# A prologue in another order, filler matmuls, and a last tile by halves

**Trace summary.** The page is one execution under the profiler, slowest core; times in us unless marked ns, Lnnn a source line. Parts: engine busy times, 40 slices in busy tenths (PEclk is TensorE's granted clock), DMA queues, the critical chain, the costliest instruction groups (busy, mean ns, idle before and its releaser), DMA issues.

```text
span 1162.5 us, 18151 instructions; the slowest of 8 cores (1159.9 to 1162.5 us)
## 1 busy us (share of the span) xinstructions
PE 1123.5 (97%) x5128; PEld 511.4 (44%) x5232; DVE 875.9 (75%) x1388; ACT 716.9 (62%) x1080; POOL 351.1 (30%) x508
## 2 busy tenths in 40 slices
PE   3899899999999999999999999999999999999997
PEld 2444344444444444444444444444444444444443
DVE  5756889876667889886586788987756978898633
ACT  4826577784556467776456647777564655777821
POOL 3801474721011145540111116462001102646100
PEclk9999899999999999999999999999999999999999
DMA  9895410215331001112441202011434100101211
GB/s 210 126 168 82 73 37 1 38 37 163 109 91 37 2 19 19 23 33 73 127 156 26 37 1 37 2 37 37 136 100 128 28 10 1 37 1 38 55 55 73
DMA packets 106513, 71.56 MB, mean 62 GB/s; under 512 B 90928, under 2 KB 91056, under 8 KB 106416
## 3 DMA queue, kind: packets, MB, share of 16 engines
q1 hardware_dynamic: 98352, 55.71, 18.9%
q0 software_dynamic: 8064, 14.68, 8.4%
HBM read 46.26 MB, written 16.78 MB: 54 GB/s over the span
## 4 chain that ended last, share of the span: by engine, by line
PE 92%; DVE 3%; issue 2%; ACT 2%; DMA 1%; POOL 0%; SPq 0%; DVEq 0%; ACTq 0%; POOLq 0%
PE G L402 42%; PE G L415 19%; PE G L417 18%; PE G L472 4%; PE G L474 3%; PE G L437 2%; ACT X L838 1%; PE TD L472 1%; PE TD L474 1%; DVE X L567 1%; DVE S L684 1%; PE TD L501 1%; DMA R<-x 1%; PE TD L384 0%; ACT E L965 0%
## 5 line engine op out<-in xcount | busy, mean ns | idle before, releaser
L567 DVE SCALAR_TENSOR_TENSOR X<-zfm,small,X 128x512 bf16<-128x512 bf16 x448 | 323.8, 762 | 26.2 <-ACT X L838 26.2
L838 ACT ACTIVATE X<-zfm,sml_s 128x512 bf16<-128x512 bf16 x448 | 287.9, 710 | 1.9 <-PE G L402 1.7
L402 PE MATMUL G<-X,fwkt_s 128*128 128x512 bf16 x939 | 209.2, 379 | 1.1
L415 PE MATMUL G<-fwrt_s,X 128*128 128x512 bf16 x512 | 194.1, 379 | 1.2
L417 PE MATMUL G<-fwrt_s,X 128*128 128x512 bf16 x492 | 186.5, 379 | 0.0
L415 PE MATMUL G<-fwvt_s,E 128*128 128x512 bf16 x480 | 182.0, 379 | 0.9
L1030 POOL TENSOR_SCALAR small<-small 128x1 f32<-128x1 f32 x96 | 27.9, 290 | 501.4 <-DVE small L559 454.7
L417 PE MATMUL G<-fwvt_s,E 128*128 128x512 bf16 x462 | 175.1, 379 | 0.0
L589 DVE SCALAR_TENSOR_TENSOR E<-E,G 128x1024 f32<-128x1024 f32 x64 | 78.1, 1220 | 111.9 <-PE G L417 96.1
L879 ACT ACTIVATE E<-G 128x1024 f32<-128x1024 f32 x64 | 65.0, 1016 | 138.7 <-PE G L417 125.6
L774 ACT ACTIVATE ztm<-R,small 128x1024 bf16<-128x1024 f32 x96 | 117.7, 1233 | 47.3 <-POOL small L1036 46.1
(11 more groups left out here) (78 smaller groups left out, 1354.2 us busy)
## 6 DMA issues: line engine op xcount, KB each, us to landing
R<-x SPq DMA_DIRECT2D x32, 512.0 KB, 3.8
out<-R SPq DMA_DIRECT2D x32, 512.0 KB, 2.6
fwkt_s<-fwkt POOLq DMA_DIRECT2D x8, 256.0 KB, 10.8
fwrt_s<-fwrt POOLq DMA_DIRECT2D x8, 256.0 KB, 10.5
fwvt_s<-fwvt POOLq DMA_DIRECT2D x8, 256.0 KB, 19.4
wkt_s<-wkt POOLq DMA_DIRECT2D x8, 256.0 KB, 28.0
wvt_s<-wvt POOLq DMA_DIRECT2D x8, 256.0 KB, 36.8
wrt_s<-wrt POOLq DMA_DIRECT2D x8, 256.0 KB, 45.6
```

What stands on the lines that cost most here:

```text
L402: last = t_.matmul(bank(f), w3[name][:, j, 128 * cc:128 * (cc + 1)], x[:, cc, :], start=cc == 0, stop=cc == 7)
L415: t_.matmul(bank(f), a, w3[name][:, cc, 0:512], start=cc == 0, stop=cc == 7)
L567: v.scalar_tensor_tensor(x, z3[seq_of(p)][:, cc, LEAD - 1:LEAD + BLK - 1], omu_ap(p, m, cc), x, ALU.mult, ALU.add).then_inc(vX, 1)
L838: s_.activation(xslot(p, m)[:, cc, :], z3[seq_of(p)][:, cc, LEAD:LEAD + BLK], AF.Identity, scale=mu_ap(p, m, cc)).then_inc(aM, 1)
```

**Timings so far.**

| | before |
|---|---|
| median of 3 runs | 1163.86 us (1163.52 to 1164.29) |
| profiled execution: its time, its span | 1163.99 us, 1162.5 us |
| PE (TensorE matmul) busy | 1123.5 us, 97% |
| DVE (VectorE) busy | 875.9 us, 75% |
| ACT (ScalarE) busy | 716.9 us, 62% |
| POOL (GpSimd) busy | 351.1 us, 30% |
| share of PE in the chain that ended last | 92% |

**Task.**

```python
# x: (16, 2048, 1024) float32; _layernorm without weights; weights 1024 x 1024
x = x + 0.5 * ffn(_layernorm(x))
x = x + attn(_layernorm(x))
x = x + 0.5 * ffn(_layernorm(x))

def ffn(x):                      # x_prev: x moved down by one token
    xr = mu_r * x + (1.0 - mu_r) * x_prev
    xk = mu_k * x + (1.0 - mu_k) * x_prev
    r = sigmoid(xr @ W_r.T)
    return r * (square(relu(xk @ W_k.T)) @ W_v.T)

def attn(x):                     # 16 heads
    k, v, r = mix_k(x) @ Wk.T, mix_v(x) @ Wv.T, sigmoid(mix_r(x) @ Wr.T)
    # per head, over the tokens: num = sa + exp(u + k) v, den = sb + sum(exp(u + k)),
    # sa and sb decay by exp(-exp(time_decay)) and take up exp(k) v and sum(exp(k))
    return (r * num / den) @ Wo.T
```

**Change tried.** GpSimd asks for the first four pieces of `fwkt` in one go once the third token tile is in, instead of two after the first tile and two after the first rstd. TensorE gets one or two more matmuls behind each of the first four transpositions, on data and into a bank that nothing reads. The transpositions of phases 1 and 2, the statistics, norms and mixes around them and the tanh tiles of phase 1 change their places in the lists of TensorE, VectorE and ScalarE. The v tile of the last phase's last tile is computed in two halves of 512 columns, and gated, added and stored by halves.

```diff
@@ -441,8 +446,20 @@
                         mm.then_inc(sK, 1)
             for j in range(4, 8):
                 chunk(p, 0, "fwkt", j, f0 + j).then_inc(sK, 1)
-                if p == 0:
+                if p == 0 and j == 5:
+                    transposes(1, 0)
+                    transposes(1, 1)
+                elif p == 0 and j > 5:
                     transposes(1, j - 4)
+
+        def last_v_tile(f, c):
+            for h in range(2):
+                bank_free(f + h)
+                for cc in range(8):
+                    mm = t_.matmul(bank(f + h), ka(NPH - 1, cc)[:, c],
+                                   w3["fwvt"][:, cc, BLK * h:BLK * (h + 1)],
+                                   start=cc == 0, stop=cc == 7)
+                mm.then_inc((sVh, sV)[h], 1)
 
         def ffn_rest(p):
             fi = ffn_no(p)
@@ -454,14 +471,20 @@
                 if name[0] == "r":
                     token_tile(p, t, r_banks(p, t), lambda cc: x[:, cc, c],
                                "fwrt").then_inc(sR, 1)
-                    if p == 1 and t in (1, 2):
-                        transposes(2, 2 * t - 2)
-                        transposes(2, 2 * t - 1)
+                    if p == 1 and t == 0:
+                        transposes(2, 0)
+                        transposes(2, 1)
                 else:
                     if t == 0:
                         t_.wait_ge(vKa, 8 * fi + 8)
+                    if (p, t) == (NPH - 1, 3):
+                        last_v_tile(v_banks(p, t), c)
+                        continue
                     token_tile(p, t, v_banks(p, t), lambda cc: ka(p, cc)[:, c],
                                "fwvt").then_inc(sV, 1)
+                    if p == 1 and t == 0:
+                        transposes(2, 2)
+                        transposes(2, 3)
 
         def attn(p):
             f0, ai = rv_fill(p), attn_no(p)
@@ -516,9 +539,18 @@
                 last = o_pair(3, cc)
             last.then_inc(sO, 1)
 
+        def kept_busy(t):
+
+
+            t_.wait_ge(sLoad[0][0], 16)
+            for _ in range(2 if t == 3 else 1):
+                t_.matmul(bank(5), rtile(0, 0)[:, 0:128], rtile(0, 0)[:, 0:BLK],
+                          start=True, stop=True)
+
         t_.wait_ge(sIdb, 16)
         for t in range(4):
             transposes(0, t)
+            kept_busy(t)
         first_k_stage(0)
         first_k_stage(1)
         ffn_rest(0)
@@ -601,9 +633,10 @@
                 stats(0, t)
             for t in range(4):
                 evict_z(0, t)
+            stats(1, 0)
             for cc in range(8):
                 mix(0, 0, cc)
-            for t in range(4):
+            for t in range(1, 4):
                 stats(1, t)
             for t in range(4):
                 evict_z(1, t)
@@ -622,13 +655,14 @@
                 stats(2, t)
             for t in range(4):
                 gated_tile(1, t)
+                if t == 1 or t == 2:
+                    mix(2, 0, 4 * t - 4)
+                    mix(2, 0, 4 * t - 3)
                 residual(1, t)
-                if t == 2:
-                    for cc in range(4):
-                        mix(2, 0, cc)
+                if t == 1 or t == 2:
+                    mix(2, 0, 4 * t - 2)
+                    mix(2, 0, 4 * t - 1)
                 stats(3, t)
-            for cc in range(4, 8):
-                mix(2, 0, cc)
             for cc in range(4):
                 mix(2, 1, cc)
 
@@ -636,6 +670,25 @@
 
 
             return p == 2 or p > 2 and is_attn(p - 1)
+
+        def last_tile():
+
+            p, n = NPH - 1, 4 * ffn_no(NPH - 1) + 4
+            a, b = slice(0, BLK), slice(BLK, C)
+            y, r, vb = th(p, 3), rtile(p, 3), banks(v_banks(p, 3))
+            v.wait_ge(aTf, n)
+            v.wait_ge(sVh, 1)
+            v.scalar_tensor_tensor(y[:, a], y[:, a], 1.0, vb[:, a], ALU.add,
+                                   ALU.mult).then_inc(vUh, 1)
+            v.wait_ge(vUh, 1)
+            v.scalar_tensor_tensor(r[:, a], y[:, a], 0.25, r[:, a], ALU.mult,
+                                   ALU.add).then_inc(vRh, 1)
+            v.wait_ge(sV, n)
+            v.scalar_tensor_tensor(y[:, b], y[:, b], 1.0, vb[:, b], ALU.add,
+                                   ALU.mult).then_inc(vU, 1)
+            v.wait_ge(vU, n)
+            v.scalar_tensor_tensor(r[:, b], y[:, b], 0.25, r[:, b], ALU.mult,
+                                   ALU.add).then_inc(vR, 1)
 
         def ffn(p):
             q, nx = p + 1, p + 2
@@ -651,6 +704,9 @@
                 for cc in range(8):
                     mix(q, 0, cc)
             for t in range(4):
+                if (p, t) == (NPH - 1, 3):
+                    last_tile()
+                    continue
                 gated_tile(p, t)
                 mixes = ([(t // 2, 4 * (t % 2) + i) for i in range(4)]
                          if spread else [(1, 2 * t), (1, 2 * t + 1)])
@@ -905,23 +961,23 @@
                 mu_z(1, 1, j)
             for t in range(4):
                 tanh_tile(0, t)
-            tanh_tile(1, 0)
             norm(2, 0)
             norm(2, 1)
-            tanh_tile(1, 1)
+            tanh_tile(1, 0)
             column_before(2)
             evict_z(2, 0)
             norm(2, 2)
             evict_z(2, 1)
             norm(2, 3)
-            tanh_tile(1, 2)
             evict_z(2, 2)
             evict_z(2, 3)
+            tanh_tile(1, 1)
             for cc in range(4):
                 mu_z(2, 0, cc)
-            tanh_tile(1, 3)
+            tanh_tile(1, 2)
             for cc in range(4, 8):
                 mu_z(2, 0, cc)
+            tanh_tile(1, 3)
             for cc in range(8):
                 mu_z(2, 1, cc)
 
@@ -1045,11 +1101,10 @@
 
 
 
-        g.wait_ge(sLoad[0][0], 16)
-        weight("fwkt", 0, 2)
         g.wait_ge(sSml, 16)
         rstd(0, 0)
-        weight("fwkt", 2, 4)
+        g.wait_ge(sLoad[0][2], 16)
+        weight("fwkt", 0, 4)
         for t in range(1, 4):
             rstd(0, t)
         weight("fwkt", 4, 8)
@@ -1132,6 +1187,14 @@
         def stored(p, t):
 
             s, b = seq_of(p), block_of(p)
+            if (p, t) == (NPH - 1, 3):
+                y.wait_ge(vRh, 1)
+                y.dma_start(out_d[rows(p, t), 0:BLK],
+                            rtile(p, t)[:, 0:BLK]).then_inc(sSh, 16)
+                y.wait_ge(vR, 4 * p + t + 1)
+                y.dma_start(out_d[rows(p, t), BLK:C],
+                            rtile(p, t)[:, BLK:C]).then_inc(sStore[s][t], 16)
+                return
             y.wait_ge(vR, 4 * p + t + 1)
             y.dma_start(out_d[rows(p, t), :],
                         rtile(p, t)).then_inc(sStore[s][t], 16)
@@ -1154,6 +1217,7 @@
         for s in range(2):
             for t in range(4):
                 y.wait_ge(sStore[s][t], 16 * NBLK)
+        y.wait_ge(sSh, 16)
         y.nop()
 
     with nc.Block() as block:
```

More of the change, by code:

```diff
@@ L278, in _build_nc @@
     sTd = [sem("z_transposed_even"), sem("z_transposed_odd")]
+    sVh = sem("last_v_half")
+    vUh = sem("last_gated_half")
+    vRh = sem("last_residual_half")
+    sSh = sem("last_store_half")
     sK = sem("k_chunk")
```

**Forecast.** TensorE, busy for 97% of the span, was taken to bound the kernel. Gains of 1 (prologue) + 1.7 (phase 2) + 1.3 (end) = 4.0 us gave 1159.9 us, between 1156.0 and 1163.5 us 8 times in 10.

**After the run.** Change in run time: +0.43%.

| | before | after |
|---|---|---|
| median of 4 runs | 1163.74 us (1163.52 to 1164.29) | 1168.85 us (1168.73 to 1169.14) |
| ratio after to before | | 1.0043, 95% interval 1.003 to 1.0055 |
| profiled execution: its time, its span | 1163.99 us, 1162.5 us | 1169.14 us, 1167.6 us |
| spans of the eight cores | 1159.9 to 1162.5 us | 1161.1 to 1167.6 us |
| PE busy, share of the span | 1123.5 us, 97% | 1134.2 us, 97% |

The change made the kernel 5.1 us slower. PE is busy 10.7 us longer, of which the filler matmuls are a part: busy time alone says nothing here.

What follows compares the result with a forecast made beforehand.

Steps and rivals of the forecast that it cites:

- The prologue: Start of the kernel: faster first K-stage matmuls, less later rstd steps and early statistics, for a net gain of 1 us.
- 3 us won by the fillers: Prologue: fillers keep TensorE nearly busy, so the first 31 chunk matmuls run at 0.22 us each, 3 us less.
- 0.9: Prologue: GpSimd's four weight issues ahead of the last three rstd steps may make their end 0.9 us later.
- 1.4: Prologue: the next phase's first statistics, 1.4 us of VectorE, move ahead of the mixes.
- named way to end slower: Prologue: late first weights or early statistics of an unlanded tile hold the first matmuls some 6 us; about 1167 us.
- Phase 2: Phase 2: TensorE's 4.51 us wait vanishes, mostly returning at the denominator matmul; 2.7 us less 1, net 1.7 us.
- The closer transposes: Phase 2 term: the closer transposes may cost 1 us for the fourth norm.
- The end: After the last matmul: two VectorE steps on half the columns, 1.2 us less, and a halved store; 1.3 us counted.

**Why the prediction was wrong.**

The forecast was a gain of 4 us; the kernel became 5.1 us slower. The main cause is the later request for the first four pieces of `fwkt`. Put alone into the kernel before it took 1171.82 us (the kernel before, run beside it, 1163.96), and taken out of the changed kernel it took 1163.47 us instead of 1168.85.

**The prologue, forecast as a net gain of 1 us: the step that failed.** (Its terms, 3 us won by the fillers less 0.9 and 1.4, give 0.7.) I had priced the request as time on GpSimd and left its landing out of the sum; a landing too late was only the named way to end slower, with a loss of 6 us. On the core that became the slowest the first K stage starts 5.0 us later and then stands 4.1 us for two weight pieces, and the second K stage starts 8.6 us later (51.63 instead of 43.02 us). This is what lies behind it:

- The request leaves DMA time unused and then has to share. Between 12 and 18 us the DMA engines were 59% busy after, and full before. Pieces asked for from 11.7 us on then went out among the four token loads of phase 1: on the eight cores the fourth was asked for 2.0 to 2.9 us later than before and landed 3.7 to 8.5 us later (before at 20.9 to 22.8, after at 26.4 to 31.1 us). When, in the kernel with the late request alone, those loads were held back, the median of the pieces from issue to landing fell from 12.2 to 14.6 us to 5.9 to 8.3 us, and the waits were gone. The Trainium skill says in "DMA: Bandwidth & Descriptors", section "Queues, rings and completion order", that each DMA engine takes the queues that have work in turn; the runs agree. In the run with the loads held back the tokens came late instead, and it took 1169.63 us, so this order of the transfers did not make up for the late request; no other was run.
- rstd came 2.6 us later, not 0.9: the last one ended at 18.29 instead of 15.71 us on this core. I had counted the four issues, but not that GpSimd, which runs its list in order, first stands until the third tile is in (11.70 us), and the second rstd stands behind both. With the waits for weights gone, in the run with the loads held back, this alone still let the K stage begin about 2 us later. The rest of the 5.0 us is, by the trace, that of the fillers and the early statistics; without the fillers the transposes ended 1.7 us sooner, but then the weights were waited for all the same.
- The waits took back what the fillers had won. The first two matmuls of the stage stood 0.21 us apart; after the waits the granted clock was 0.50 from 31 to 36 us (1.2 GHz), and 29 matmuls took 8.83 us, 0.43 us apart at first and 0.22 from about 36 us on. That is no slower than before, when 32 took 10.21 us on this core, but the forecast 3 us were gone. On the core that waited only 0.46 us, 28 matmuls took 6.42 us.

**The fillers.** The forecast that they bring the first K stage to 0.22 us for each matmul holds where nothing delays that stage afterwards: with the request and the early statistics as before, 32 matmuls took 7.07 us on the slowest core (8.5 to 10.2 us on the six cores of the kernel before that waited for no weight). No run took the fillers out of that kernel, so what they are worth there in time is not shown. Each of these float32 matmuls takes about 1.8 us at the lower clock, more than the 0.4 to 1.7 us for which TensorE stood between the first transposes on the slowest core before. With late weights they brought nothing: without them the changed kernel took 1168.29 us, within 0.6 us of 1168.85.

**The early statistics, forecast at 1.4 us.** Their work is 1.5 us, but they also waited for their tile. With the request as before VectorE stood 2.32 us in front of them, and moving them back gave 2.3 us (1161.13 instead of 1163.47 us). In the changed kernel this wait was hidden, because everything was later than the tile.

**Phase 2, forecast as a net gain of 1.7 us.** The mechanism was right: the 4.5 us at the start of the K stage went, and TensorE stood 3.43 us at the denominator matmul instead. The size was off. From the first r matmul of phase 0 to the first matmul of phase 3 the core that became the slowest took 120.24 us before and 120.93 us after; over the eight cores it nets between a loss of 0.7 and a gain of 1.1 us. On the slowest core the denominator matmul came 2.3 us sooner, counted from that first r matmul, which is more than the forecast 1.7 us (2.7 less 1 for the transposes), and what ran behind it gave 3.0 us back. That is the clock: from 142 to 146 us the granted clock was 0.50, the denominator took 2.05 us instead of 1.10, and the next 16 matmuls 5.71 us instead of 3.62. The 4.5 us stand before had a slow stretch of its own (granted clock 0.59 from 119 to 122 us) that went with it; the forecast had priced the waits alone. The closer transposes cost 1.1 us (from the first r matmul to the end of phase 1's last v tile 57.20 us before, 58.32 after), as forecast.

**The end, forecast at 1.3 us.** From the last matmul to the end of the span the time fell from 5.81 to 4.06 us, a gain of 1.75 us: two steps of 0.7 us in place of two of 1.23 us, and a shorter store.

On the slowest core of after this gives 8.6 + 0.7 - 1.75 = 7.6 us, the difference of its spans (1160.0 and 1167.6 us). The kernel's time rose by less, because another core was the slowest before. Without the request and the early statistics the rest of the change is worth having: 1161.13 us, a ratio of 0.9976 (0.9965 to 0.9987). Which of its parts bring that was not run apart; the gain at the end (1.75 us on the slowest core of the changed kernel) is read from the trace.

**What to carry to other kernels.**

While a prologue is bound by transfers, a transfer that is asked for later leaves DMA time unused, and it lands among what was asked for meanwhile: here 2.0 to 2.9 us in the asking became 3.7 to 8.5 us in the landing. Read the DMA share of each stretch, and price a request by its landing, not by its issue; look first whether the landing has any slack. A wait moved to another place on the bounding engine has two prices: what it stands, and what it runs slowly afterwards if the clock falls. On an engine that takes its list in order, a step moved ahead brings its own wait along; look up when its input lands before it is put in front of work that is due.

**What the runs showed of the hardware.**

- A float32 matmul of 128x512 took TensorE about 1.8 us at the lower clock (from 17.75 us to the next transposition at 19.57 us in the changed kernel), some four times the 0.43 us from one bf16 matmul of that shape to the next at that clock. The denominator matmul, of the same shape and type, shows the clock: its records took 2.05 us where the granted clock was 0.50, and 1.10 us where it was 1.00; the filler's took 2.02 us. As a filler it is dear.
- The same stand of 3.44 us at the denominator, in one execution, was followed by 2.04 us for that matmul on one core (granted clock 0.50 from 134 to 140 us) and by 1.10 us on another (1.00 from 132 to 136 us). The Trainium skill, "TensorE: Matmul & The Clock Gate", "Part 1: The HAM clock gate", says that the gate follows how busy the engine was recently, and that the point at which it turns varies between runs; here it varied between two cores of one execution. Which of them one gets was not to be foreseen from the traces.
- In the prologue of the kernel before, matmuls stood 0.43 us apart while the granted clock column read 1.00. That spacing is the one at a granted clock of 0.50 later on. In the first stage of this kernel the spacing of the matmuls was the better witness of the clock.
